# Turning attention probabilities with a diagonal of one over their sums

**Profiler page.** One profiled execution on the slowest core, in us unless ns is written; L12 is line 12 of the kernel. 1 busy time (PEld: TensorE's weight loads), 2 busy tenths in 40 slices (PEclk: granted clock), 3 DMA queues, 4 the chain that ended last, 5 costly groups with the idle time before them and its releaser, 6 DMA issues.

```text
span 420.3 us, 7004 instructions; the slowest of 8 cores (413.8 to 420.3 us)
## 1 busy us (share of the span) xinstructions
PE 393.0 (93%) x2424; PEld 304.7 (73%) x2424; DVE 299.1 (71%) x893; ACT 219.5 (52%) x543; POOL 170.8 (41%) x188
## 2 busy tenths in 40 slices
PE   8899999898789999999999899999999998998896
PEld 3866875676458877776888677768886775787794
DVE  3314977979998689758949878698589767834543
ACT  1144413443898246469962644798347376833320
POOL 1000558765103999403505768033159600000490
PEclk9579999999789999999999999999999998999999
DMA  6854311000100030000042000006000000000011
GB/s 174 294 121 100 122 63 50 1 2 5 48 0 8 15 130 29 0 1 2 2 142 64 5 2 0 0 2 170 18 9 2 1 0 2 2 12 9 6 51 50
DMA packets 22195, 17.96 MB, mean 43 GB/s; under 512 B 9932, under 2 KB 20112, under 8 KB 22160
## 3 DMA queue, kind: packets, MB, share of 16 engines
q1 hardware_dynamic: 22160, 17.52, 13.9%
HBM read 14.37 MB, written 2.10 MB: 39 GB/s over the span
## 4 chain that ended last, share of the span: by engine, by line
PE 56%; DVE 20%; POOL 6%; DMA 5%; ACT 5%; issue 4%; SPq 1%; DVEq 0%; POOLq 0%; ACTq 0%
PE bank L976 10%; PE bank L998 9%; PE bank L868 5%; PE bank L852 5%; PE bank L884 4%; PE bank L935 4%; PE bank L805 4%; DMA half_shift<-f 4%; DVE share_b L1442 2%; PE bank L717 2%; POOL rn L1724 2%; DVE share_b L1421 2%; DVE ss L1404 2%; ACT share_a L1119 2%; DVE share_b L1419 2%
## 5 line engine op out<-in xcount | busy, mean ns | idle before, releaser
L805 PE MATMUL bank<-wqkv_sb,hTq 128*128 128x512 f32 x288 | 72.8, 401 | 1.5 <-DVE share_b L1421 1.0
L976 PE MATMUL bank<-hTf,w_sb 128*128 128x512 f32 (+1 forms) x330 | 66.7, 353 | 3.4 <-DVE hTf L1395 1.5
L1119 ACT ACTIVATE share_a<-share_a,lowest 128x256 f32<-128x256 f32 (+1 forms) x128 | 60.4, 476 | 11.6 <-DVE lowest L1454 11.4
L805 PEld LDWEIGHTS bank<-wqkv_sb,hTq 128*128 128x128 f32 x288 | 52.7, 188 | 15.7 <-DVE share_b L1421 3.1
L976 PEld LDWEIGHTS bank<-hTf,w_sb 128*128 128x128 f32 x330 | 52.5, 189 | 14.3 <-DVE hTf L1395 3.1
L1454 DVE CUSTOM_DVE_ANT_0 share_a<-bank,mask 128x256 f32<-128x256 f32 (+1 forms) x128 | 44.2, 384 | 12.9 <-PE bank L852 12.4
L1724 POOL TENSOR_TENSOR rn<-ss,minus_half 128x16 f32<-128x16 f32 x16 | 46.9, 2930 | 1.3
L1467 DVE TENSOR_SCALAR share_a<-share_a,rs 128x256 f32<-128x256 f32 (+1 forms) x128 | 42.0, 370 | 2.3
L868 PE MATMUL bank<-ident,share_a 128*128 128x128 f32 x224 | 37.2, 289 | 5.6 <-ACT share_b L1129 3.3
L868 PEld LDWEIGHTS bank<-ident,share_a 128*128 128x128 f32 x224 | 25.4, 144 | 19.1 <-issue 11.2
L1609 POOL TENSOR_TENSOR rstd<-mv,eps_t 128x2 f32<-128x2 f32 (+1 forms) x12 | 2.4, 196 | 90.4 <-DVEq L1552 67.3
(11 more groups left out here) (180 smaller groups left out, 753.0 us busy)
## 6 DMA issues: line engine op xcount, KB each, us to landing
w_st<-in_L_ffn_wqkv_dram SPq DMA_DIRECT2D x2, 1536.0 KB, 11.1
w_st<-in_L_ffn_w_dram SPq DMA_DIRECT2D x4, 640.0 KB, 4.0
w_sb<-in_L_ffn_w_dram SPq DMA_DIRECT2D x2, 640.0 KB
x<-in_L_attn_x_dram SPq DMA_DIRECT2D x2, 512.0 KB, 7.3
share_a<-in_L_wmod_dram SPq DMA_DIRECT2D x1, 1024.0 KB, 13.3
x_spill<-x SPq DMA_DIRECT2D x2, 512.0 KB, 3.1
attn_wT<-in_L_ffn_wo_dram SPq DMA_DIRECT2D x2, 512.0 KB, 4.8
w_st<-x_spill SPq DMA_DIRECT2D x2, 512.0 KB, 5.3
```

The costliest lines, as they stand in the source:

```text
L805: last = pe.matmul(ps[j][:], hTq[:, a, c, tile(t)], wqkv_sb[:, b, c, j * INNER:(j + 1) * INNER], start=(n == 0), stop=(n == len(TERMS) - 1))
L976: last = pe.matmul(w1_bank(o, k)[:, 0:width], w1_sb[:, b, q, at:at + P], hTf[:, a, q, tokens], start=(n == 0), stop=(n == len(TERMS) - 1))
L1119: act.activation(keys, keys, ACT.Exp, bias=lowest[:, k:k + 1], scale=-1.0, accum_out=sums[:, k:k + 1]).then_inc(exp_ready, 1)
```

**Timings so far.**

- median of three runs: 422.46 us (419.45 to 431.55)
- the profiled execution: 422.1 us
- its span on the slowest core: 420.3 us (cores 413.8 to 420.3)
- TensorE matmuls, busy: 393.0 us (93%), 2424 instructions
- TensorE weight loads, busy: 304.7 us (73%)
- VectorE, busy: 299.1 us (71%), 893 instructions
- ScalarE, busy: 219.5 us (52%), 543 instructions
- GpSimd, busy: 170.8 us (41%), 188 instructions
- the chain that ended last: TensorE 56%, VectorE 20%, GpSimd 6%
- granted clock of TensorE, mean per core: 0.972 to 0.992

**Task.**

```python
def local_attention(q, k, v):            # b, heads, n, 64
    w = n // WINDOW                      # WINDOW = 128, n = 512: four windows
    bq = q.reshape(b, h, w, WINDOW, d) * QK_SCALE
    bk, bv = look_around(k), look_around(v)      # the window before, and its own
    sim = jnp.einsum('bhwid,bhwjd->bhwij', bq, bk)
    sim = jnp.where(mask, -jnp.finfo(sim.dtype).max, sim)
    attn = jax.nn.softmax(sim, axis=-1)
    return jnp.einsum('bhwij,bhwjd->bhwid', attn, bv)
...
for l in range(DEPTH):                   # DEPTH = 2
    x = _layer(x, ...)                   # x + attention, then x + feed-forward
```

**Change tried.** VectorE no longer scales the probabilities in place. It writes, for each head of the step, a 128 by 128 diagonal with one over the row sums (the unit matrix times the broadcast reciprocals, both heads in one instruction), in one of four buffers. TensorE then multiplies the unscaled probabilities, as the stationary operand, with that diagonal in an ordinary fp32 product, where before it used its transposing mode with the unit matrix. The result in PSUM is the same scaled and turned block. VectorE waits for the turn of four steps before, as it writes over that buffer.

```diff
+        over_sums = sb("over_sums", [P, PAIRS, 2, P])
...
                 for a, (h, j) in enumerate(blocks):
-                    last = pe.transpose(prob_bank(n)[:, tile(a)], prob[:, w % 2, m, h, tile(j)], ident[:])
+                    last = pe.matmul(prob_bank(n)[:, tile(a)], prob[:, w % 2, m, h, tile(j)], over_sums[:, m, h], start=True, stop=True)
                 last.then_inc(pT_filled, 1)
...
                 dve.wait_ge(rs_ready, nth(o, NSIM, n + 1))
-                for h in range(2):
-                    keys = prob[:, w % 2, m, h, (0 if w else P):2 * P]
-                    last = dve.tensor_scalar(keys, keys, rs[:, 2 * n + h:2 * n + h + 1], None, ALU.mult)
-                last.then_inc(prob_ready, 1)
+                if o or w:
+                    dve.wait_ge(pT_filled, nth(o, NSIM, n - PAIRS + 1))
+                dve.tensor_tensor(over_sums[:, m], ident[:].rearrange("p (h d) -> p h d", h=1).broadcast_to([P, 2, P]),
+                                  rs[:, 2 * n:2 * n + 2].rearrange("p (h d) -> p h d", d=1).broadcast_to([P, 2, P]), ALU.mult).then_inc(prob_ready, 1)
```

**Effect.** New time over old: 1.0486, so slower.

| | before | after |
|---|---|---|
| median | 421.51 us (four runs, 419.45 to 431.55) | 441.82 us (four runs, 440.3 to 452.19) |
| ratio | | 1.0486, 95% interval 1.0432 to 1.054 |
| span of the slowest core, profiled execution | 420.3 us | 440.1 us |
| median of the eight spans | 415.4 us | 437.6 us |
| TensorE records (matmul) | 2424, 393.0 us busy | 2648, 416.3 us busy |

Some executions of every kernel take several per cent longer while one half of the chip has a lower granted clock (the kernel before took 421.3 to 460.1 us in one series), so the ratio goes by undisturbed executions alone, and the experiments list each kernel's lowest time.

The account below looks back on a forecast made before the run. The prediction took TensorE to bound the attention stages after the first. Stage changes of 0, 5, 5 and 4 us made 14 us, to 436.5 us, between 428 and 446; slower by over 2% had 0.82.

Parts of the forecast that it names:

- the forecast's mechanism: Attention stages, TensorE with little slack after the first: fp32 products double the turning records, 6.7 us more work a pass.
- The rival: Turning on TensorE: second records hide behind loads and pauses, VectorE's 5 us a pass comes through; 415 us, no separate chance.
- The doubling of records: Turning line on TensorE: an ordinary fp32 product is issued twice, a transposition once, so 224 records become 448.
- The price of a record: TensorE turning: a full-wide record about 119 ns; four more per head pair 0.48 us, 6.7 us a pass, 27 us over four.
- Removed work on VectorE: Attention passes: 32 scalings become 16 products, freeing about 5 us a pass; a shorter exponential-to-turn chain leaves middle stages 5 us each.
- The first stage: First attention pass: TensorE's 6.7 us of new work fits its 6.7 us slack, VectorE is relieved; change 0, 3 us either way.
- The last stage: Last attention pass, TensorE busy 37.20 of 40.00 us: to grow by 4 us.
- The new wait: VectorE's wait for an older turn: already implied by the score products it reads, so it should cost nothing.

**Why the prediction was right, and where its sizes were off.**

**The main cause.** The fp32 product takes TensorE two records per 128 by 128 block where the transposing mode takes one, and TensorE is the bound of the two middle attention stages and of the later part of the first and the last. The turning line went from 224 to 448 records; the stages grew by 1.7, 6.5, 6.9 and 5.3 us, 20.4 us in all, beside 20.3 us between the medians. With VectorE left as it was and only the transposition replaced by an fp32 product with the unit matrix, the kernel took 441.7 us against 421.3; with the diagonals still made and waited for but the blocks transposed (and so left unscaled), 419.5 us. This was the forecast's mechanism, and it held. Its sum was 14 us, to 436.5, where 20.4 came, to 441.8. The 6.4 us that it lacked are 1.7 in the first stage, 1.5 and 1.9 in the middle ones and 1.3 in the last. The rival, that the second record would hide in pauses and loads already there, held only in one stretch of the first stage, and for about 1.4 us of pauses in the last.

**The doubling of records** was read before the change from the products with v, which are ordinary fp32 products: 224 of them, 448 records, while 224 transpositions held 224. That was right to the record.

**The price of a record** was taken as 119 ns, from 32 half-wide records in 1.90 us, side by side in twos. Measured: a head pair went from 0.59 to 1.09 us, or from 0.44 to 0.89, which is 125 or 112 ns for each of four more records; 56 more in a stage cost 6.5 and 6.9 us, where 6.7 had been worked out. The mean of a record on the page, 285 ns, would have said more than twice as much: records overlap, and the pace comes from the chain.

**Removed work on VectorE** was to free 5 us of that engine a pass and to give 1.7 us of the 6.7 back in each middle stage, through a shorter chain from exponential to turn. That step failed, and took 3.4 us off the sum without cause. VectorE's line went from 42.0 to 30.0 us, 3 us a pass, as the new product takes 469 ns where one scaling took 370 on the mean. More to the point, TensorE was busy 42.48 of 42.60 us and 42.20 of 42.20 in those stages, so there was no wait for VectorE to shorten. Measured directly, leaving the scaling out altogether while TensorE kept its transpositions gave 42.2 us in each of them, against 42.6 and 42.2.

**The first stage** had been given a change of 0: VectorE was the busier, 36.56 of 42.00 us, and TensorE's 6.7 free us were to take up its 6.7 us of new work. The size was off by 1.7 us between the medians, and the reason was wrong. With no scaling at all that stage came to 41.8 us instead of 42.3. For 14 us in its midst it is ScalarE that never rests (13.99 of 14.00 us), and on the slowest core TensorE's new records do hide there. Then the stage drains, and the drain is TensorE's. On the slowest cores the stage went from 41.1 to 44.2 us, 3.1 longer, and 2.8 of that is turning in the drain: five pieces of the chain that took 2.97 us take 5.79. (The medians are only 1.7 apart as the cores differ in this stage, 41.2 to 42.7 us before and 43.8 to 44.8 after; why they do is open.) The five pieces before and after (start us, us, piece):

```profile
126.53 0.63 PE bank L868 x4
...
129.05 0.59 PE bank L868 x4
...
131.08 0.44 PE bank L868 x4
...
132.39 0.87 PE bank L868 x8
...
136.79 0.44 PE bank L868 x4
```

```profile
126.84 1.13 PE bank L869 x8
...
129.87 1.09 PE bank L869 x8
...
132.40 0.89 PE bank L869 x8
...
134.16 1.79 PE bank L869 x16
...
139.46 0.89 PE bank L869 x8
```

Slack counted over a stage was not slack where the work fell.

**The last stage** was given 4 us and grew by 5.3. On a core with the clock full throughout it, TensorE was busy 39.15 of 41.20 us before and 45.89 of 46.50 after: 6.7 us more work, of which only 1.4 went into pauses, where the 4 us had left 2.7 of the 6.7 to be taken up. On the slowest core the stage grew by 3.7 only, from 42.8 to 46.5 us. Before, that core had a stretch of 8 us in it with a mean granted clock of 0.79, and TensorE busy 6.65 us of it; three of eight cores showed such a stage, with 42.8 us where the others had 41.2. The windows view of the kernel before, the last stage of core 1 and that stretch of core 0:

```profile
336.20:377.40 41.20, 39.15 (x325) 30.44 (x324) 27.38 (x131) 27.59 (x88) 0.90 (x2) 1.00 0.02 5
...
347.00:355.00 8.00, 6.65 (x32) 4.23 (x29) 5.13 (x28) 4.74 (x19) 0.00 (x0) 0.79 0.01 2
```

After, no core had a fall there, and TensorE has fewer gaps in the stage. With the diagonals made but the blocks transposed, five of eight cores had such a fall (0.79 over 8 us) just behind the last stage instead, and what follows that stage took them 39.3 to 39.4 us where it took the other three 37.9. In the profiled executions the kernels with 224 records of turning lost such 1.4 to 1.6 us to the clock on three or five of eight cores, in the last stage or just behind it, and those with 448 on none. Why the clock fell on some cores only is not settled.

**The new wait** for the turn of four steps before was called free. It was: with it in place and the blocks transposed, 419.5 us.

The Trainium skill, "FP8 and Floating Point Precision", section TensorE Precision Notes, says that true fp32 goes through the array in four passes. The traces agree: 0.89 us for four blocks is 223 ns a block, and four passes of 128 columns at 2.4 GHz, the clock granted there, are an estimated 213 ns. A transposition at 0.44 us for four, 110 ns a block, takes as long as two such passes (107 ns).

**What to carry to other kernels.**

Before a transposition is folded into a product to save work elsewhere, count the records that each form leaves in the trace for one call: an fp32 transposition left one here, an fp32 product two. Folding a scale into the turn pays only where the engine that loses work bounds the stretch; here TensorE had 0.1 us free in 42.6, and 10.8 us less of VectorE over the kernel bought at most 0.6 us in any stage. And read slack by pieces of the chain, as the first stage, with 6.7 us of TensorE free, ended in a drain with none.

**What the runs showed of the hardware that was not expected.**

A full-size fp32 weight load of an ordinary record takes 193 ns and that of a transposing record 141 ns, on the page of the kernels concerned, yet for eight records back to back that difference shows as 0.07 us (1.09 against 1.02), under 10 ns a record.

With every block transposed twice, 112 of the 402 records of a middle stage were transpositions, and the granted clock stayed at 1.00 there. The Trainium skill, "TensorE: Matmul & The Clock Gate", Part 4 (PE-mode transpose), says that the full clock did not engage for transpositions in a kernel measured there. No run here has a stretch of transpositions alone, so none tests that.
